# One rotation table, four early input blocks, and a new order of work on four engines in an eight-core cross-attention and feed-forward kernel

**Trace summary.** How to read it: one execution, slowest core, us unless ns; L and a number is a source line. 1 busy time by engine, 2 the same in 40 slices (tenths; PEclk the granted TensorE clock), 3 DMA queues, 4 the chain that set the end, 5 groups by cost and what they waited for, 6 DMA issues and landing times.

```text
span 109.3 us, 2921 instructions; the slowest of 8 cores (108.3 to 109.3 us)
## 1 busy us (share of the span) xinstructions
PE 99.7 (91%) x1104; PEld 69.7 (64%) x1104; DVE 72.0 (66%) x245; ACT 59.8 (55%) x149; POOL 51.2 (47%) x101
## 2 busy tenths in 40 slices
PE   6998995898999999999999999999889989799771
PEld 2264582474786889979999986595446537433440
DVE  5415999765962425529573868998975427999871
ACT  5004354465579483364466563281287388598970
POOL 8600768104704262968941448930999004362000
PEclk9999999999999999999999999999999999999997
DMA  3999999700000000000000000000000000000012
GB/s 59 196 248 315 297 325 301 191 19 6 0 0 0 6 3 3 0 6 0 0 0 0 0 6 0 0 3 6 0 0 6 0 6 0 0 3 0 0 30 72
DMA packets 2462, 5.75 MB, mean 53 GB/s; under 512 B 272, under 2 KB 1424, under 8 KB 2192
## 3 DMA queue, kind: packets, MB, share of 16 engines
q1 hardware_dynamic: 1872, 3.07, 9.9%
q10 hardware_dynamic: 576, 2.50, 8.1%
HBM read 5.30 MB, written 0.26 MB: 51 GB/s over the span
## 4 chain that ended last, share of the span: by engine, by line
PE 47%; DVE 15%; issue 9%; ACT 9%; POOL 8%; DMA 8%; SPq 1%; DVEq 0%; ACTq 0%; POOLq 0%
PE PS L869 12%; PE PS L884 11%; DMA pack_d<-in_pack_d 8%; DVE nmax L1235 6%; PE PS L721 4%; PE PS L780 4%; PE PS L753 3%; POOL Qmasked L492 3%; ACT hact L1113 2%; ACT P L1044 2%; PE PS L654 2%; POOL fw1q L539 1%; PE PS L855 1%; POOL fw2q L539 1%; DVE pack_e L1342 1%
## 5 line engine op out<-in xcount | busy, mean ns | idle before, releaser
L1235 DVE TENSOR_REDUCE nmax<-PS 128x8 f32<-128x1024 f32 x16 | 19.1, 1219 | 3.9 <-PE PS L721 3.8
L1085 ACT ACTIVATE hid<-PS,pack_f 128x128 f32<-128x128 f32 (+1 forms) x48 | 16.4, 401 | 8.7 <-PE PS L869 8.4
L1044 ACT ACTIVATE P<-PS 128x1024 f32<-128x1024 f32 x16 | 15.9, 1027 | 5.4 <-PE PS L761 5.4
L462 POOL TENSOR_SCALAR var_eps<-moments 128x1 f32<-128x1 f32 x16 | 3.6, 227 | 28.5 <-DVE moments L1175 28.4
L869 PE MATMUL PS<-xgT,pack_g 128*128 128x128 f32 (+1 forms) x96 | 16.7, 312 | 0.0
L884 PE MATMUL PS<-pack_h,hid 128*128 128x128 f32 x128 | 16.7, 276 | 0.0
L884 PEld LDWEIGHTS PS<-pack_h,hid 128*128 128x128 f32 x128 | 15.6, 192 | 0.2
L869 PEld LDWEIGHTS PS<-xgT,pack_g 128*128 128x128 f32 x96 | 13.8, 191 | 0.8
L721 PE MATMUL PS<-Kmasked,Q 32*128 32x512 f32 x64 | 9.1, 639 | 1.9 <-DVE nmax L1235 1.5
L608 PE MATMUL PS<-warm 128*128 128x512 bf16 x28 | 9.0, 469 | 1.0 <-POOL warm L435 1.0
L471 POOL TENSOR_TENSOR rstd<-var_eps,minus_half 128x1 f32<-128x1 f32 x16 | 9.0, 568 | 0.6
(11 more groups left out here) (175 smaller groups left out, 192.3 us busy)
## 6 DMA issues: line engine op xcount, KB each, us to landing
pack_h<-in_pack_h ACTq DMA_DIRECT2D x1, 1024.0 KB, 12.0
pack_g<-in_pack_g SPq DMA_DIRECT2D x1, 1024.0 KB, 18.2
pack_j<-in_pack_j ACTq DMA_DIRECT2D x1, 834.5 KB, 18.1
pack_i<-in_pack_i SPq DMA_DIRECT2D x1, 512.0 KB, 18.4
pack_b<-in_pack_b SPq DMA_DIRECT2D x1, 320.0 KB, 6.0
pack_e<-in_pack_e ACTq DMA_DIRECT2D x1, 320.0 KB, 8.2
pack_c<-in_pack_c ACTq DMA_DIRECT2D x1, 260.0 KB, 4.9
fb<-in_fb SPq DMA_DIRECT2D x1, 256.0 KB, 16.7
```

The costliest lines, as they stand in the source:

```text
L1044: act.activation(P[u % 4][:, 8 * p:8 * p + 8, :], bank("turned", u, p).rearrange("p (h q) -> p h q", h=8), ACT.Exp).then_inc(exp_ready, 1)
L1085: act.activation(hid[expert(g, e) % HID_BUFFERS][:, c, 0:n, :], bank("hid", g, e)[:, c * n * 128:(c + 1) * n * 128].rearrange("p (b q) -> ...
L1235: dve.tensor_reduce(nmax[:, u, 8 * p:8 * p + 8], bank("max", u, p).rearrange("p (h k) -> p h k", h=8), AX.X, ALU.max, negate=True).then_in ...
```

**Timings so far.**

- median of 3 runs (lowest, highest): 111.90 us (111.73, 111.94)
- profiled execution: its own time: 111.53 us
- span of its slowest core, first to last instruction: 109.3 us
- spans of the 8 cores: 108.3 to 109.3 us
- TensorE busy with matmuls: 99.7 us, 91% of the span
- of this, the 28 matmuls on the constant: 9.0 us
- VectorE, ScalarE, GpSimd busy: 72.0, 59.8, 51.2 us
- mean granted TensorE clock, by core: 0.992 to 1.000
- chain of waits that ended last, by engine: TensorE 47%, VectorE 15%, issue 9%, ScalarE 9%, GpSimd 8%, DMA 8%

**Task.**

```python
# layer 0
q, k, v = rope(LN(x) @ Wq), rope(ctx @ Wk), ctx @ Wv
x = x + softmax(q @ k.T * 8**-0.5) @ v @ Wo
w, idx = top_k(softmax(LN(x) @ Wg + bg), 2)          # 8 experts, 2 taken
x = x + sum_e comb[e] * (relu(LN(x) @ W1[e] + b1[e]) @ W2[e] + b2[e])
# layer 1
q, k, v = rope(LN(x) @ q_w.T + q_b) * 8**-0.5, rope(ctx @ k_w.T + k_b), ctx @ v_w.T + v_b
x = x + local_softmax(q @ k.T, window of 64 back) @ v @ o_w.T + o_b
x = x + bitlinear(gelu(bitlinear(LN(x), W1, b1)), W2, b2)   # ternary weights, 8-bit rows
```

**Modification.** The rotation tables of queries and keys, which differed by the factor 8**-0.5 alone, become one table per layer, and the factor moves into the head mask `hmask`. The early inputs become four blocks in place of two: b loses its table, the query weights leave c and become block q, and c holds the one table and the masks. SyncE's queue now has a, c, d, f, g, i, and ScalarE's has b, q, e, j, h. The waits follow: the first query projection waits for q, the key rotation of layer 0 for c. The keys of layer 1 get semaphores of their own, so that their order against those of layer 0 is free. `scores_turned` is split in two calls. The lists of calls of all four engines are in a new order, and `BANKS` is given out anew to fit it. The matmuls on the constant go from 28 to 16. Everything else, the arithmetic of each call included, is as it was.

```diff
 PACKS = {
     "a": (("x0", D), ("ident", 128)),
-    "b": (("ctx0", S), ("wk0", 2 * D), ("ropek0", 2 * 128)),
-    "c": (("wq0", 2 * D), ("ropeq0", 2 * 128), ("hmask", PER_ROW), ("pick", PER_ROW)),
+    "b": (("ctx0", S), ("wk0", 2 * D)),
+    "c": (("rope0", 2 * 128), ("hmask", PER_ROW), ("pick", PER_ROW)),
+    "q": (("wq0", 2 * D),),
     "d": (("x1", D), ("ctx1", S), ("identb", 64)),
     "e": (("x2", D), ("x3", D), ("ctx2", S), ("ctx3", S), ("wv0", D)),
...
-    "j": (("wk1", 2 * D), ("wq1", 2 * D), ("wv1", D), ("rope1", 4 * 128), ("mask", ROWS * 2 * 64), ("bq", 2), ("bk", 2),
+    "j": (("wk1", 2 * D), ("wq1", 2 * D), ("wv1", D), ("rope1", 2 * 128), ("mask", ROWS * 2 * 64), ("bq", 2), ("bk", 2),
...
         @block.sync
-            for p in "abdfgi":
+            for p in "acdfgi":
...
         @block.scalar
-            first_table(); second_queue(); xnT_out(0); mask_keys_act(0); xnT_out(1); mask_keys_act(1); xnT_out(2)
+            first_table(); second_queue("bqejh"); xnT_out(0); mask_keys_act(0); mask_keys_act(1); xnT_out(1);
...
         @block.tensor
-            keep_warm(10, "xn", 0); turn_xn(0); keep_warm(8, "k", 0); project_k(0); project_q(0); keep_warm(6, "xn", 2); project_k(1)
-            scores(0); keep_warm(3, "xn", 2); turn_xn(1); project_k(2); keep_warm(1, "xn", 2); turn_xn(2)
-            project_q(1); project_v(0); project_q(2); turn_max(0); scores(1); scores_turned(0); scores(2)
...
-            moe_out(2, 7); scores(6); scores_turned(4); turn_max(5); turn_xn(7); project_q(7); scores_turned(5)
-            scores(7); turn_max(6); weighted(4, 0); weighted(4, 1); weighted(5, 0); weighted(5, 1)
...
+            keep_warm(9, "xn", 0); project_k(0); keep_warm(1, "xn", 0); turn_xn(0); keep_warm(2, "q", 0);
+            project_q(0); keep_warm(2, "xn", 2); project_k(1); keep_warm(2, "xn", 2); scores(0); project_v(0);
+            turn_xn(1); project_q(1); turn_xn(2); project_k(2); project_q(2); turn_max(0); scores(1);
+            turned_products(0); turned_shift(0); scores(2); turn_max(1); turn_xn(3); weighted(0, 0); weighted(0, 1);
...
+            moe_out(2, 4); moe_out(2, 5); moe_out(2, 6); moe_out(2, 7); turn_max(4); scores(6); turned_products(4);
+            turned_shift(4); turn_xn(7); project_q(7); turn_max(5); turned_products(5); turned_shift(5); scores(7);
+            turn_max(6); weighted(4, 0); weighted(4, 1); weighted(5, 0); weighted(5, 1); turned_products(6);
...
         @block.vector
-            zero_values(); norm_stats(0, 0); norm_moments(0, 0); normalise(0); rotate_k(0); rotated_k(0)
-            rotate_q(0); norm_stats(0, 1); rotated_q(0); norm_moments(0, 1); rotate_k(1); norm_stats(0, 2)
-            rotated_k(1); norm_stats(0, 3); norm_moments(0, 2); normalise(1); maxima(0, 0); normalise(2)
...
+            zero_values(); norm_stats(0, 0); norm_moments(0, 0); normalise(0); rotate_k(0); rotated_k(0);
+            norm_stats(0, 1); norm_moments(0, 1); rotate_q(0); rotated_q(0); rotate_k(1); normalise(1); rotated_k(1);
+            norm_stats(0, 2); norm_moments(0, 2); maxima(0, 0); normalise(2); maxima(0, 1); rotate_q(1); max_high(0);
...
-        tables = np.stack([cc * q_scale, ss * q_scale, cc, ss], 0)
+        tables = np.stack([cc, ss], 0)
...
-    out["hmask"] = ((p[:, None] // DH) % PER_ROW == np.arange(PER_ROW)[None, :]).astype(np.float32)
+    out["hmask"] = ((p[:, None] // DH) % PER_ROW == np.arange(PER_ROW)[None, :]).astype(np.float32) * np.float32(DH ** -0.5)
```

More of the change, by code:

```diff
@@ L69 @@
[L69 to L72, removed]
[7 rows of a table removed]
-    (("turned", 5, 0), 0), (("turned", 5, 1), 4), (("max", 7, 0), 2), (("max", 7, 1), 6), (("mt", 6), 1),
[4 rows of a table removed]
+    (("xn", 0), 0), (("k", 0), 1), (("q", 0), 2), (("xn", 2), 3), (("k", 1), 0), (("max", 0, 0), 4),
@@ new lines @@
+    (("max", 0, 1), 6), (("v", 0), 2), (("xn", 1), 0), (("q", 1), 0), (("k", 2), 1), (("q", 2), 6), (("mt", 0), 7),
+    (("max", 1, 0), 2), (("max", 1, 1), 4), (("turned", 0, 0), 6), (("turned", 0, 1), 0), (("max", 2, 0), 2),
[4 rows of a table added]
+    (("o", 3), 3), (("hid", 0, 0), 4), (("hid", 0, 1), 6), (("hid", 0, 2), 2), (("y", 0, 0), 1), (("hid", 0, 3), 2),
+    (("y", 0, 1), 3), (("b2", 0), 7), (("y", 0, 2), 2), (("hid", 0, 4), 3), (("hid", 0, 5), 6), (("y", 0, 3), 1),
+    (("hid", 0, 6), 3), (("gate", 1), 6), (("gate", 2), 0), (("hid", 0, 7), 3), (("hid", 1, 0), 0), (("y", 0, 4), 6),
@@ new lines @@
+    (("hid", 1, 1), 7), (("y", 0, 5), 1), (("y", 0, 6), 6), (("y", 0, 7), 7), (("y", 1, 0), 1), (("y", 1, 1), 6),
+    (("hid", 1, 2), 0), (("hid", 1, 3), 7), (("hid", 1, 4), 1), (("hid", 1, 5), 3), (("b2", 1), 0),
+    (("hid", 1, 6), 7), (("hid", 1, 7), 2), (("hid", 2, 0), 1), (("y", 1, 2), 3), (("y", 1, 3), 4),
+    (("hid", 2, 1), 5), (("xn", 4), 2), (("xn", 5), 7), (("y", 1, 4), 6), (("q", 4), 0), (("b2", 2), 7),
+    (("q", 5), 3), (("y", 1, 5), 4), (("y", 1, 6), 0), (("y", 1, 7), 6), (("y", 2, 0), 1), (("max", 4, 0), 4),
@@ new lines @@
+    (("max", 4, 1), 2), (("hid", 2, 2), 6), (("y", 2, 1), 1), (("hid", 2, 3), 0), (("hid", 2, 4), 6),
+    (("hid", 2, 5), 4), (("max", 5, 0), 0), (("max", 5, 1), 2), (("xn", 6), 5), (("y", 2, 2), 6), (("y", 2, 3), 7),
+    (("q", 6), 5), (("hid", 2, 6), 0), (("hid", 2, 7), 1), (("y", 2, 4), 5), (("y", 2, 5), 6), (("y", 2, 6), 4),
+    (("y", 2, 7), 7), (("mt", 4), 5), (("max", 6, 0), 0), (("max", 6, 1), 2), (("turned", 4, 0), 6),
+    (("turned", 4, 1), 4), (("xn", 7), 0), (("q", 7), 0), (("mt", 5), 1), (("turned", 5, 0), 2),
@@ L85 @@
+    (("turned", 5, 1), 6), (("max", 7, 0), 4), (("max", 7, 1), 0), (("mt", 6), 2), (("o", 4), 3), (("o", 5), 2),
+    (("turned", 6, 0), 4), (("turned", 6, 1), 6), (("mt", 7), 0), (("turned", 7, 0), 0), (("turned", 7, 1), 4),
[3 rows of a table added]
 ]
@@ L271, in build @@
         k_turning = sem("k_turning")
+        k1_turning = sem("k1_turning")
+        k1_ready = sem("k1_ready")
         k_biased = sem("k_biased")
@@ L478, in mask_keys @@
                     pool.wait_ge(loaded["c"], 16)
-                if unseen(pool, k_ready, run_of(L, s) + 1):
+                if L == 0 and unseen(pool, k_ready, run_of(L, s) + 1):
                     pool.wait_ge(k_ready, run_of(L, s) + 1)
+                if L == 1 and unseen(pool, k1_ready, layer1_run(run_of(L, s)) + 1):
+                    pool.wait_ge(k1_ready, layer1_run(run_of(L, s)) + 1)
                 pool.tensor_tensor(K4[u][:, :, :], K[L][:, s, :].unsqueeze(1).broadcast_to([128, PER_ROW, 128]),
@@ L501, in rotate_k1 @@
                                    kbias[j][:, :, :].rearrange("p a (b t) -> p a b t", b=n),
-                                   rope_k[L].unsqueeze(2).broadcast_to([128, 2, n, 128]), ALU.mult
-                                   ).then_inc(k_turning, 1)
+                                   rope[L].unsqueeze(2).broadcast_to([128, 2, n, 128]), ALU.mult
+                                   ).then_inc(k1_turning, 1)
             def rotated_k1(j):
                 L, first, n = KEYS[j]
-                if unseen(pool, k_turning, j + 1):
-                    pool.wait_ge(k_turning, j + 1)
+                if unseen(pool, k1_turning, layer1_run(j) + 1):
+                    pool.wait_ge(k1_turning, layer1_run(j) + 1)
                 pool.tensor_tensor(K[L][:, first:first + n, :].rearrange("p b t -> p (b t)"), ktmp[j][:, 0, :],
-                                   ktmp[j][:, 1, :], ALU.add).then_inc(k_ready, 1)
+                                   ktmp[j][:, 1, :], ALU.add).then_inc(k1_ready, 1)
             def with_bo(s):
@@ L581, in biased @@
                 pool.tensor_tensor(xb[:, s, :], X[s], fb2[:, :], ALU.add).then_inc(f_xb, 1)
[L583 to L596, removed]
+            constants_small(); constants(0); constants(1); constants(2); constants(3); norm_eps(0, 0);
@@ new lines, in _ @@
+            inverse_std(0, 0); norm_eps(0, 1); inverse_std(0, 1); constants(4); spread_pick(); mask_queries(0);
+            norm_eps(0, 2); inverse_std(0, 2); mask_keys(2); mask_keys(3); norm_eps(0, 3); inverse_std(0, 3);
+            constants(5); mask_queries(1); mask_queries(2); mask_queries(3); rotate_k1(3); rotate_k1(4);
+            norm_eps(1, 0); norm_eps(1, 1); inverse_std(1, 0); inverse_std(1, 1); gate_gap(0); gate_weights(0);
+            gate_picks(0); rotated_k1(3); norm_eps(1, 2); norm_eps(1, 3); inverse_std(1, 2); inverse_std(1, 3);
@@ new lines, in _ @@
+            gate_gap(1); mask_keys(4); mask_keys(5); ternary_round(0); gate_gap(2); ternary_low(0); gate_weights(1);
+            gate_picks(1); gate_weights(2); norm_eps(2, 0); norm_eps(2, 1); inverse_std(2, 0); inverse_std(2, 1);
+            gate_picks(2); rotated_k1(4); mask_keys(6); mask_keys(7); mask_queries(4); norm_eps(2, 2);
+            inverse_std(2, 2); mask_queries(5); with_bo(0); with_bo(1); with_bo(2); ternary_high(0); norm_eps(2, 3);
+            with_bo(3); inverse_std(2, 3); ternary_round(1); mask_queries(6); mask_queries(7); ternary_low(1);
@@ L598, in _ @@
```

(114 more changed lines are left out.)

69 lines of the change are left out of this document (1 added, 68 removed), and 22 rows, old and new, of the table BANKS.

**Outcome.** Slower: a run takes 2.2% more time than it did.

| | before | changed |
|---|---|---|
| median, same chip (lowest, highest) | 111.94 us (111.73, 112.72) | 114.33 us (113.95, 115.20) |
| ratio, 95% interval | | 1.0222 (1.0174 to 1.0269) |
| profiled execution: time, span of the slowest core | 111.53, 109.3 us | 113.95, 111.8 us |

The change made the kernel 2.2% slower, with an interval of 1.7 to 2.7%. The page of the changed kernel, slowest core (core 6): the span, TensorE's busy time, its busy tenths and its granted clock in 40 slices.

What follows compares the result with a forecast made beforehand. Input waits up to the first scores, then TensorE, bound the kernel. 111.9 us less 2.1 us at the start, with middle and tail zero, gave 109.8, taken as 109.7 us, range 108.4 to 111.2 us.

Steps and rivals of the forecast that it cites:

- Where the change acts, and that the start gains: Up to the first scores the kernel waits for inputs; an earlier start should pass through to the end.
- The size of the start's gain: 2.1 us: Block d lands at about 7.4 us instead of 10.0, so first scores start near 8.6 us instead of 10.7.
- The middle I count as zero.: Behind the start, TensorE is the limit with matmuls the change neither removes nor speeds up; effect zero.
- The strongest way to the other side.: Fewer constant matmuls idle TensorE before first scores, its clock falls, layer 1's passage waits; about 112.3 us; slower: chance 0.09.
- The tail: Gelu, rounding and down projection keep their ScalarE and VectorE chain; reordering counts as zero, error 0.5 us either way.

**Why the prediction was wrong.**

The prediction was 109.7 us, 2.2 us faster than before; measured were 114.33 us, 2.4 us slower, outside of its range of 108.4 to 111.2 us.

**Where the change acts, and that the start gains.** Right in kind. The first scores start at 9.07 us in the median core where they started at 10.34. With the new blocks alone, in the old order, the kernel took 110.71 us against 111.71, a ratio of 0.991, so an earlier start does reach the end.

**The size of the start's gain: 2.1 us.** Too large; it was 1.27 us by the medians and 0.97 us on core 6, on whose rows the sum was worked out. The sum counted the bytes ahead of block d on its own queue alone, 292 KB in place of 480, and put d at 7.4 us. On core 6 it landed at 8.1 us (1.64 + 6.5), while the other queue moved b, q and e, which I take for the reason and which no run tries, and the query projection, which stands ahead of the second key projection in TensorE's order, waited for block q until 7.7 us (1.54 + 6.2).

**"The middle I count as zero."** This is the step that failed. The sum took it from TensorE being busy for nearly all of 24 to 56 us that the start's gain would pass through, and never costed the stretch of 14 to 24 us in the new order. There TensorE waits twice on every core, 1.2 us before the scores of unit 2 and 0.7 us before the transpose of x of sequence 3, with 1.3 us of small matmuls between. Within 0.3 us of the end of the second its clock falls to the lower level, on two to four of the eight cores in each run: on core 6 the windows of 21 to 25 us show 0.54, 0.50, 0.50 and 0.75, which sums to 1.7 us lost. The time is that of the slowest core, and in all five runs the slowest core was one whose clock fell.

**The main cause, shown.** TensorE's clock, fallen behind the two waits, is the main cause. With seven idle matmuls put into the waits and nothing else changed, the clock stayed up on every core in ten runs and the kernel took 112.06 us against 111.71 of the kernel before, a ratio of 1.0032 in place of 1.0222, so 1.9% or 2.1 us came back. Of these a fall itself is 1.5 us on its core by the profile (8.1 to 8.2 us from the scores of unit 2 to those of unit 3, against 6.6 us on the cores without it); over the five runs the fallen cores were 2.0 us slower than the others. What makes up the rest was not taken apart. The second wait has a cause of its own, which the prediction did not count either: the new order starts a masking of queries on GpSimd 0.05 us before VectorE normalises x of sequence 3, and VectorE's operation takes 1.07 us in place of 0.35. With GpSimd made to start behind it, by one more semaphore wait, the kernel took 111.73 us against 111.80, a ratio of 0.9993: wait and clock together make up the whole 2.2%. How often the clock falls goes with the waits: in 0 of 80 core executions with both filled (0.5 us of the first stayed), 4 of 80 with the first of 1.2 us alone, 1 of 32 with 0.5 and 0.7 us left, 16 of 40 with 1.2 and 0.7 us, and 28 of 32 with 1.2, 0.8 and 0.8 us. The kernel before waits 1.5 us once and 0.5 us some 5 us later, and kept its clock in all 104 core executions of 13 runs. Why it falls on some cores and not on others with the same waits stays open.

The Trainium skill has both mechanisms. "SBUF — State Buffer", section "SBUF: two separate sides", says that VectorE and GpSimd have one port pair in common, that for certain forms of VectorE's operations one of the two holds it for a whole instruction, and that the other is blocked meanwhile; the traces agree, for operations of 0.17 and 0.35 us took 0.56 to 1.13 us beside a masking, while VectorE's reductions of PSUM beside a masking kept their 1.2 us. Not every operation was stretched: a step of 0.27 us that turns queries in SBUF, started 0.04 us behind a masking of keys on core 6, kept its time, and that masking and the next took 2.21 us where two of this size took 2.04 us at 19.81 us. "TensorE: Matmul & The Clock Gate", section "HAM oscillation — how this bites in real kernels", tells of a kernel whose waits for a DMA, some 3 to 5 us between short pieces of work, bring the clock down again and again; the traces agree that waits do it, and differ in that waits of 1.2 and 0.7 us were enough here, for one fall on a core in the middle of the profiled execution.

**"The strongest way to the other side."** It named the clock, and put it in the wrong place: TensorE idle before the first scores for want of matmuls on the constant. The traces of the changed kernel show something of it on one core in eight. By the trace core 1 reached full clock only at 10.4 us, where the others had it by 6.6 us (two matmuls on the constant take 1.06 us at 9.25 and 0.59 us at 10.68); its first key projection took 1.23 us, on core 5 it took 0.61, and its scores started at 11.20 us. Core 1's timeline:

```profile
5.89 1.23 PE L657 MATMUL PS<-pack_b 128*128 128x128 f32 x4 [0.88 <-DMA pack_b<-in_pack_b]
...
8.40 1.06 PE L674 MATMUL PS<-xnT,pack_q 128*128 128x128 f32 x4
...
11.20 1.14 PE L724 MATMUL PS<-Kmasked,Q 32*128 32x512 f32 x8
```

That core was not the slowest there. A core that came to full clock late was the slowest in the profile of the kernel with both waits filled (110.3 us, the others 108.8 to 109.3) and in the one with GpSimd held back (109.7, the others 108.1 to 108.7). So this part of it cost up to 1 us in two profiles. The kernel with the old order and the new inputs, which starts with ten idle matmuls and not nine, has no such core in its profile; whether the tenth matters wasn't tried.

**What is left of the new order.** With its clock and its second wait mended, the new order takes 111.73 us where the old order with the same inputs takes 110.71, 0.8% by the two ratios. The median cores lose 0.55 us of these 0.8% (0.9 us) between the first scores and the end. By the starts of the same calls it is 0.16 us ahead up to the experts' first product (26.44 us after the first scores against 26.60), loses 0.43 us in the experts (38.41 us against 37.98) and 0.25 us at the passage to layer 1 (14.12 against 13.87), and 0.03 us in the tail. The tail, counted as zero with an error of 0.5 us, was right. What makes up the 0.43 and the 0.25 us was read from traces alone and not tried.

**What to carry to other kernels.**

When a kernel's order is made new, walk each engine's list through the stretch where the limiting engine is not yet fed, and look for waits that fall close together: on eight cores a clock that fell in two core executions of five set the time of all five runs. Put an operation of VectorE that TensorE waits for ahead of a long SBUF operation of GpSimd, by a semaphore if need be, and not beside it; GpSimd's added wait cost nothing that shows in 111.73 us against 111.80. Where waits can't be removed, try a few matmuls on a constant, in a bank that is free then: seven of them held the clock here in all ten runs.

**What the runs showed of the hardware that was not expected.**

- Two cores with the same program, the same waits (1.2 and 0.7 us) and nearly the same times differ: on one the clock falls, on the other it stays at 1.00. The profile of a single core, or one run, can miss it.
- Moving 0.8 us of GpSimd's work ahead of a masking by one place cost about 1.0% (1.032 against 1.022): three short operations of VectorE (0.17, 0.17 and 0.35 us alone) took 0.56, 0.91 and 1.13 us, TensorE's waits behind them grew, and the clock fell on 28 of 32 cores in place of 16 of 40.
- Seven matmuls that compute nothing, 1.85 us together on core 6, made an eight-core kernel 1.9% faster.
